# Fetching 24 of the 832 chunks of each of three graph layers row by row from SyncE and ScalarE instead of by GpSimd's indirect gather

**Trace summary.** The page is one execution under the profiler, slowest core; times in us unless marked ns, Lnnn a source line. Parts: engine busy times, 40 slices in busy tenths (PEclk is TensorE's granted clock), DMA queues, the critical chain, the costliest instruction groups (busy, mean ns, idle before and its releaser), DMA issues.

```text
span 5881.5 us, 48712 instructions
## 1 busy us (share of the span) xinstructions
PE 3861.4 (66%) x14645; PEld 2728.6 (46%) x14646; DVE 2582.0 (44%) x6892; ACT 1011.5 (17%) x2877; POOL 3369.5 (57%) x3534
## 2 busy tenths in 40 slices
PE   5675565666665555588986555555655555567999
PEld 5664443445443433355654333333533333355666
DVE  6767665665444444444443322222422222233434
ACT  6814333333000000022221000000300000014121
POOL 0055777775677777720017777777477777743222
PEclk9998777777667777798996777777877777777999
DMA  2154333333333333310013333333333333334221
GB/s 65 36 139 121 107 106 107 107 106 102 106 103 105 105 105 105 105 31 28 19 36 103 104 105 105 105 105 100 100 105 105 105 105 105 105 97 144 68 98 52
DMA packets 281241, 552.97 MB, mean 94 GB/s; under 512 B 86322, under 2 KB 167075, under 8 KB 280977
## 3 DMA queue, kind: packets, MB, share of 16 engines
q0 software_dynamic: 168496, 457.67, 27.0%
q1 hardware_dynamic: 106214, 85.77, 4.8%
q10 hardware_dynamic: 6268, 6.40, 0.4%
HBM read 490.90 MB, written 61.69 MB: 94 GB/s over the span
## 4 chain that ended last, share of the span: by engine, by line
POOL 50%; PE 22%; issue 18%; DVE 4%; ACT 4%; DMA 2%; DVEq 0%; SPq 0%; POOLq 0%; ACTq 0%
POOL WORK L564 50%; PE PSA L971 4%; PE PSA L961 4%; PE PSA L851 3%; PE PSA L863 3%; ACT ACC L1002 2%; DMA WORK<-tab,SRC 1%; PE PSA L682 1%; PE PSA L774 1%; PE PSA L688 1%; PE PSA L926 1%; PE PSA L761 1%; PE PSA L791 1%; PE PSA L803 1%; PE PSA L728 1%
## 5 line engine op out<-in xcount | busy, mean ns | idle before, releaser
L564 POOL DMA_INDIRECT WORK<-tab,SRC x3284 | 3125.4, 952 | 1969.4 <-issue 981.1
L728 PE MATMUL PSA<-WORK,XIN 128*128 128x256 f32 x3984 | 1453.0, 529 | 1088.2 <-DMA WORK<-tab,SRC 841.8
L728 PEld LDWEIGHTS PSA<-WORK,XIN 128*128 128x128 f32 x3984 | 998.1, 262 | 1540.6 <-DMA WORK<-tab,SRC 1006.7
L1454 DVE TENSOR_TENSOR ACC<-ACC,PSA 64x256 f32 x1664 | 696.5, 419 | 2097.1 <-PE PSA L728 2079.1
L728 PE MATMUL PSA<-WORK,XT 128*128 128x256 f32 x2584 | 932.4, 524 | 666.8 <-DMA WORK<-tab,SRC 521.4
L728 PEld LDWEIGHTS PSA<-WORK,XT 128*128 128x128 f32 x2584 | 640.9, 260 | 959.4 <-DMA WORK<-tab,SRC 658.4
L1042 ACT ACTIVATE WORK<-PSA 128x256 f32<-128x256 f32 x147 | 54.8, 377 | 2169.6 <-PE PSA L761 2169.1
L1427 DVE TENSOR_TENSOR XIN<-PSA,DST 128x512 f32<-128x512 f32 x378 | 256.7, 680 | 2.4 <-DVE PSA L1438 1.8
L971 PE MATMUL PSA<-ACC,WORK 128*128 128x256 f32 (+1 forms) x1024 | 223.2, 380 | 6.1 <-ACT WORK L1238 6.1
L961 PE MATMUL PSA<-WORK,ACC 128*128 128x489 f32 (+1 forms) x512 | 214.1, 579 | 5.1 <-ACT WORK L1228 5.1
L682 PE MATMUL PSA<-ACC 128*64 128x98 f32 x1664 | 161.8, 250 | 79.8 <-ACT ACC L1002 79.8
(11 more groups left out here) (282 smaller groups left out, 3413.4 us busy)
## 6 DMA issues: line engine op xcount, KB each, us to landing
WORK<-tab,SRC POOLq DMA_INDIRECT x3284, 2.8
ACC<-in_L_ffn_w SPq DMA_DIRECT2D x16, 1024.0 KB
tab<-WORK SPq DMA_DIRECT2D x98, 128.0 KB, 1.9
tab<-ACC SPq DMA_DIRECT2D x98, 128.0 KB, 1.8
slots_x<-FILL SPq DMA_DIRECT2D x4, 2080.0 KB
ACC<-slots_x SPq DMA_DIRECT2D x8, 910.0 KB
before_y<-X SPq DMA_DIRECT2D x7, 896.0 KB, 4.3
X<-in_x ACTq DMA_DIRECT2D x1, 6144.0 KB
```

The costliest lines, as they stand in the source:

```text
L564: po.indirect_dma_start(out=rows[:, 0:width], out_offset=None, in_=tab[:, :], in_offset=bass.IndirectOffsetOnAxis(ap=SRC[:, c:c + 1].bitca ...
L728: last = pe.matmul(PS[h][:, 0:D], chosen[:, j * P:(j + 1) * P], rows[:, 0:D], start=(j == 0), stop=(j == Q - 1))
L1454: return ve.tensor_tensor(rows, rows, PS[h][half, 0:D], ALU.add)
```

**Starting point.**

| what | value |
|---|---|
| median time of 3 runs | 5881.52 us (5873.44 to 5884.64) |
| time of the profiled execution | 5883.16 us |
| its span in the trace | 5881.5 us |
| mean granted clock of TensorE | 0.808 |
| busy: GpSimd, TensorE, VectorE, ScalarE | 57%, 66%, 44%, 17% |
| indirect gathers of GpSimd, line 564 | 3284 into the ring, 44 into X |

**Computes.**

```python
def _gcn_layer(x, W, b, src, dst, norm, n_nodes):
    xt = x @ W
    msg = xt[src] * norm[:, None]
    agg = jax.ops.segment_sum(msg, dst, num_segments=n_nodes)
    return jax.nn.relu(agg + b)
...
def gcn_conv(h, W, b):
    m = (h @ W)[src] * norm[:, None]
    return jax.ops.segment_sum(m, dst, num_segments=n) + b
...
x = x + _L0_gnn_ref(...)      # layers 0 and 1
x = x + _L0_ffn_ref(...)      # two of eight experts, on every node
x = x + _L1_gnn_ref(...)      # layers 2 and 3
x = x + _L1_ffn_ref(...)      # one of eight experts for each node
```

**Change tried.** In layers 1, 2 and 3 the fourth chunk of groups 16, 33, ..., 203 is fetched by SyncE and that of groups 19, 36, ..., 206 by ScalarE, 12 chunks for each engine and layer. For these chunks GpSimd issues no gather. The engine first loads the chunks' node numbers to partition 0 with 12 DMAs; for each chunk it then loads 128 node numbers into registers, 32 at a time, issues 128 DMAs of one row, each with an address from a register, into a side buffer (two for each engine), and waits until all have landed before the next chunk. TensorE waits for three gathers in the ring and for the side buffer in such a group. Semaphores that had been done with by then count the rows. In layer 2 ScalarE's 49 additions of a bias are spread between its chunks.

```diff
@@ -18,6 +18,7 @@
 ROW1 = D + 4
 Q = 4
 RS_ = 8
+SIDE_G, SIDE_STEP, SIDE_N = (16, 19), 17, 12
 PX = (NT - 1) * D // (Q * ROW1)
 PXT = -(-PX * Q * ROW1 // D)
 NB = -(-NE // (P * P))
@@ -203,6 +204,10 @@
         DEGROW = DIB[0:2, :]
         assert RS_ * Q * ROW1 + NPW <= 14912
+        S0 = RS_ * Q * ROW1
+        SIDE = [[WORK[:, S0 + (2 * e + b) * D:S0 + (2 * e + b + 1) * D] for b in range(2)] for e in range(2)]
+        SIDX = [WORK[0:1, S0 + 4 * D + e * SIDE_N * P:S0 + 4 * D + (e + 1) * SIDE_N * P].bitcast(i32) for e in range(2)]
+
         WB, WC = WBC[:, 0:KC * D], WBC[:, KC * D:2 * KC * D]
         REL = WBC[:, 0:EC]
         DOX = NRM[0:LOW, 0:HIGH * 4]
...
@@ -323,6 +329,9 @@
         s_dv = sem("vector_steps")
         dve = Count(s_dv)
+        s_side = ((s_metad, s_metal, s_cst), (s_e, s_cld, s_dost))
+        side_base = [[n + 16 * SIDE_N for n in counts] for counts in ((32, 16, 16), (144, 16, 16))]
+
         block = ctx.enter_context(nc.Block())
@@ -345,13 +354,38 @@
             return g - RS_ if in_x(layer, g) else turn_of(layer, g) % RS_
         def rows_of(layer, g):
-            return (ROWS_X if in_x(layer, g) else ROWS)[slot_of(layer, g) * Q:(slot_of(layer, g) + 1) * Q]
+            rows = (ROWS_X if in_x(layer, g) else ROWS)[slot_of(layer, g) * Q:(slot_of(layer, g) + 1) * Q]
+            if side_of(layer, g) is not None:
+                e, j = side_of(layer, g)
+                rows = rows[0:Q - 1] + [SIDE[e][j % 2]]
+            return rows
+
+        def side_of(layer, g):
+
+            for e, first in enumerate(SIDE_G):
+                if layer and g >= first and (g - first) % SIDE_STEP == 0 and (g - first) // SIDE_STEP < SIDE_N:
+                    return e, (g - first) // SIDE_STEP
+            return None
+
+        def on_pool(layer, g):
+            return Q if side_of(layer, g) is None else Q - 1
+
+        landed_of = {}
+        landed = [0] * RS_
+        for layer in range(4):
+            for g in range(NGR):
+                if not in_x(layer, g):
+                    landed[slot_of(layer, g)] += 16 * on_pool(layer, g)
+                    landed_of[layer, g] = landed[slot_of(layer, g)]
         def wait_rows(engine, layer, g):
             if in_x(layer, g):
                 engine.wait_ge(s_rx[slot_of(layer, g)], 16 * Q)
             else:
-                engine.wait_ge(s_row[slot_of(layer, g)], 16 * Q * (turn_of(layer, g) // RS_ + 1))
+                engine.wait_ge(s_row[slot_of(layer, g)], landed_of[layer, g])
+                if side_of(layer, g) is not None:
+                    e, j = side_of(layer, g)
+                    engine.wait_ge(s_side[e][layer - 1], side_base[e][layer - 1] + 16 * P * (j + 1))
         def per_tile(v, width):
             return v.rearrange("p (t a) -> p t a", a=1).to_broadcast([P, NT, width])
@@ -399,6 +433,28 @@
         def slot_d(t):
             return PS[3 + t % 3][:, 0:D]
+
+        def side_indices(engine, e, layer):
+
+            for j in range(SIDE_N):
+                c = Q * (SIDE_G[e] + SIDE_STEP * j) + Q - 1
+                engine.dma_start(SIDX[e][:, j * P:(j + 1) * P],
+                                 src[c * P:(c + 1) * P].rearrange("(a p) -> a p", a=1)).then_inc(s_side[e][layer - 1], 16)
+            engine.wait_ge(s_side[e][layer - 1], side_base[e][layer - 1])
+
+        def side_chunk(engine, kind, e, layer, tab, j):
+
+            if j >= 2:
+                engine.wait_ge(s_p, NGR * layer + SIDE_G[e] + SIDE_STEP * (j - 2) + 1)
+            for q in range(P // 32):
+                _, nodes = nc.values_load_multi_w_load_instructions(
+                    SIDX[e][0:1, j * P + 32 * q:j * P + 32 * (q + 1)], engines=(kind,), min_val=0, max_val=N - 1,
+                    skip_runtime_bounds_check_because="node numbers of the edges")
+                for r, node in enumerate(nodes):
+                    p = 32 * q + r
+                    engine.dma_start(SIDE[e][j % 2][p:p + 1, :], tab[bass.ds(node, 1), :])\
+                        .then_inc(s_side[e][layer - 1], 16)
+            engine.wait_ge(s_side[e][layer - 1], side_base[e][layer - 1] + 16 * P * (j + 1))
         @block.sync
         def _(sp):
@@ -475,7 +531,9 @@
                 sp.dma_start(sb_t.rearrange("p (k d) -> p k d", k=KC),
                              dr.rearrange("(k p) d -> p k d", p=P)).then_inc(s_w, 16)
             store_table(TAB2, tab2)
-
+            side_indices(sp, 0, 1)
+            for j in range(SIDE_N):
+                side_chunk(sp, ENG.SP, 0, 1, tab2, j)
             sp.wait_ge(s_ex, 1)
             _, chosen = nc.values_load_multi_w_load_instructions(
@@ -499,7 +557,13 @@
                 sp.dma_start(sb_t[:, :], dr.rearrange("(a d) -> a d", a=1).to_broadcast([P, D])).then_inc(s_w2, 16)
             store_table(TAB3, tab3)
+            side_indices(sp, 0, 2)
+            for j in range(SIDE_N):
+                side_chunk(sp, ENG.SP, 0, 2, tab3, j)
             store_table(TAB4, tab4)
+            side_indices(sp, 0, 3)
+            for j in range(SIDE_N):
+                side_chunk(sp, ENG.SP, 0, 3, tab4, j)
             def load_expert(e):
@@ -559,7 +623,7 @@
                     if m >= RS_ and not in_x(layer, g):
                         po.wait_ge(s_free, 4 + (m - RS_ if m < 2 * RS_ else m - RS_ + PX) + 1)
                     landed = (s_rx if in_x(layer, g) else s_row)[slot_of(layer, g)]
-                    for k, rows in enumerate(rows_of(layer, g)):
+                    for k, rows in enumerate(rows_of(layer, g)[0:on_pool(layer, g)]):
                         c = Q * g + k
                         po.indirect_dma_start(
                             out=rows[:, 0:width], out_offset=None, in_=tab[:, :],
@@ -1078,6 +1142,11 @@
                     ac.wait_ge(s_stg, NT * TAB2 + U * (i - 1))
                 ac.activation(stage(t), TU[:, t % U * D:(t % U + 1) * D], ACT.Relu).then_inc(s_put, 1)
+            ac.wait_ge(s_stg, NT * (TAB2 + 1))
+            side_indices(ac, 1, 1)
+            for j in range(SIDE_N):
+                side_chunk(ac, ENG.Activation, 1, 1, tab2, j)
+
             ac.wait_ge(s_par, 144)
             def copy_batch(i):
                 if i >= 2:
@@ -1147,10 +1216,14 @@
             deviation_of_tiles(NI + 1, BK, U)
             deviation_of_batch(NI - 1, 1)
-            for t in range(NT):
-                ac.wait_ge(s_xn, t + 1)
-                x_t = X[:, t * D:(t + 1) * D]
-                ac.activation(x_t, x_t, ACT.Identity, bias=NMR[:, t:t + 1]).then_inc(s_xb, 1)
+            ac.wait_ge(s_stg, NT * (TAB3 + 1))
+            side_indices(ac, 1, 2)
+            for j in range(SIDE_N):
+                side_chunk(ac, ENG.Activation, 1, 2, tab3, j)
+                for t in range(5 * j, min(5 * (j + 1), NT)):
+                    ac.wait_ge(s_xn, t + 1)
+                    x_t = X[:, t * D:(t + 1) * D]
+                    ac.activation(x_t, x_t, ACT.Identity, bias=NMR[:, t:t + 1]).then_inc(s_xb, 1)
             def lengths(i):
                 for u in range(U):
@@ -1174,6 +1247,11 @@
                 if i + 1 < NI:
                     lengths(i + 1)
                 stage_scaled(i)
+            ac.wait_ge(s_stg, NT * (TAB4 + 1))
+            side_indices(ac, 1, 3)
+            for j in range(SIDE_N):
+                side_chunk(ac, ENG.Activation, 1, 3, tab4, j)
+
             def copy_last(t):
                 if t >= BK:
                     ac.wait_ge(s_u6, t - BK + 1)
```

More of the change, by code:

```diff
@@ L259, in gnn_ffn @@
         s_pad, s_const = sem("pads_set"), sem("constants_ready")
-        s_x, s_e, s_w, s_par = sem("x_loaded"), sem("edges_loaded"), sem("weights_loaded"), sem("parameters_loaded")
+        s_x, s_e, s_w, s_par = sem("x_loaded"), sem("edges_loaded_then_scalar_rows_1"), sem("weights_loaded"), sem("parameters_loaded")
         s_ef, s_et, s_es = sem("edges_as_floats"), sem("edges_transposed"), sem("edge_columns_ready")
-        s_meta, s_metad, s_metal = sem("chunk_ends_ready"), sem("chunk_ends_stored"), sem("chunk_ends_loaded")
+        s_meta, s_metad, s_metal = (sem("chunk_ends_ready"), sem("chunk_ends_stored_then_sync_rows_1"),
+                                    sem("chunk_ends_loaded_then_sync_rows_2"))
         s_hh, s_hs, s_hw, s_hp = (sem("high_source_onehots"), sem("source_onehots"),
@@ L268, in gnn_ffn @@
         s_din, s_dib, s_dibd = sem("incoming_degrees_ready"), sem("degree_rows_summed"), sem("degree_rows_ready")
-        s_cst, s_cld = sem("counts_stored"), sem("count_columns_loaded")
+        s_cst, s_cld = sem("counts_stored_then_sync_rows_3"), sem("count_columns_loaded_then_scalar_rows_2")
         s_ewo, s_nmx = sem("weights_and_ones"), sem("negative_means_ready")
-        s_dost, s_accz, s_zf = sem("degree_column_stored"), sem("sums_cleared"), sem("slots_cleared")
+        s_dost, s_accz, s_zf = sem("degree_column_stored_then_scalar_rows_3"), sem("sums_cleared"), sem("slots_cleared")
         s_sz = sem("first_sums_cleared")
```

**Estimate beforehand.** GpSimd's gathers were taken to bound layers 1 to 3; 72 fewer at 1.254 us give 90 us, taken as 87 for late first chunks, with the added fetches hidden: 5795 us, range 5783 to 5940.

**Outcome.** The edit saved 1.5% of the run time.

| | before | after |
|---|---|---|
| median | 5880.94 us (5872.63 to 5887.67, 8 runs) | 5788.02 us (5784.21 to 5796.50, 7 runs) |
| ratio to before | 1 | 0.9845 (95% interval 0.9834 to 0.9857) |
| span of the profiled execution | 5881.5 us | 5783.3 us |
| indirect gathers of GpSimd into the ring | 3284 | 3212 |

The change made the kernel 92.9 us faster by the medians (84 to 98 us by the interval), as forecast (5795 us, range 5783 to 5940).

A forecast was written before the change was run, and what follows sets the result against it.

The forecast's parts named there:

- What bounds the layers: Layers 1 to 3: GpSimd's gathers bound the kernel, one every 1.25 us (0.95 busy, 0.30 issue), no wait for TensorE.
- The size: GpSimd in layers 1 to 3: 24 gathers fewer in each, 72 x 1.254 = 90 us off, taken as 87.
- late first chunks: First side chunk of a layer, with 80 us before its use, may land late; gain taken as 87 of 90 us.
- The price of a row: SyncE's and ScalarE's one-row DMAs: 0.45 to 0.58 us a row, 58 to 74 us for a chunk of 128.
- The rows behind it: Earlier trace's transfers: register-addressed, 0.58 us apart (0.37 to 0.41 issue, 0.18 register work); one-partition, issued in 0.25 to 0.32.
- the 5 to 12 us allowed: Side chunk on SyncE or ScalarE: allowance for loading 128 registers and the landing; no row priced the loads.
- the estimated 63 to 86: Whole side chunk on SyncE or ScalarE, us, against 83 us of gathers between chunks: fits in most of this range.
- The other side: Side chunks bind layers 1 to 3: row 0.70 us, chunk 92 us, layer 80 us longer, about 6120 us; slower: chance 0.25.
- a small lateness: Side chunks landing slightly after TensorE comes to them: taken up by the ring of eight groups.

**Why the prediction was right.**

The main cause of the 92.9 us: GpSimd's stream of indirect gathers bounds layers 1 to 3, and each layer has 24 gathers fewer, each worth its pitch of 1.25 us. The three streams became 30.8, 31.8 and 30.1 us shorter in the trace, 92.7 in all. With the 72 gathers left out and no fetch in their place the kernel's ratio to before was 0.9842 (0.9826 to 0.9858), that of the change 0.9845 (0.9834 to 0.9857); with the row fetch added and all gathers kept it was 1.0001 (0.9991 to 1.0010). So the missing gathers are the gain, and their replacement costs no more than the 6 us or so that the last interval leaves open.

- **What bounds the layers.** The prediction put it on GpSimd. It was read from the chain of waits (GpSimd and issue, 68%) and from a timeline in which gathers follow each other with no wait. That held, though TensorE was busier in sum (66% against 57%): in layer 1 TensorE waited 208 times for a gather to land, 442 us in all, and of its 22% of the chain only about 1% lies on the matmuls of the gathered rows.
- **The size.** 72 x 1.254 = 90 us were expected, less 3 for late first chunks. No wait of TensorE for a side chunk shows in the trace, and 92.9 came. That this lies so near 90 is in part luck, since the interval of the gain is 84 to 98 us. With 36 chunks moved, SyncE's alone, 44.9 us came off (ratio 0.9925).
- **The price of a row.** It was put at 0.45 to 0.58 us from transfers of other shapes, and measured 0.415, outside that range. The rows behind it, 0.25 us of issue and 0.18 between two, give 0.43 at the least and not 0.45, and the issue of a one-row DMA took only 0.22 us (ScalarE 0.23). The register loads took 2.12 us for 32 numbers, 8.5 us a chunk, which with the landing's 2 is in the upper part of the 5 to 12 us allowed. The prediction said that nothing priced these loads, but the trace before had some: 8 numbers in 0.60 us on VectorE, which makes 9.5 us for 128. A chunk came to 64 us, inside the estimated 63 to 86 only at its lower edge, because a row priced too high and loads priced on the low side made up for each other in part.
- **The risk.** The other side was a chunk that takes longer than the 83 us of gathers between two of an engine. It didn't come about: SyncE waited 19.7 us at a time for its buffer to be free, and even the first chunk of a layer was issued 18.6 us or more before TensorE began its group. So it was not tested whether the ring of eight groups takes up a small lateness, as the prediction held. But the mechanism is real. With the same 72 chunks moved at every 10th group, 48 us apart, the kernel took 6149.13 us against 5870.18 before on that chip: 12 x 62 us of SyncE's work in each layer ran so far behind that TensorE waited 38 us on average for each of its chunks from the third on, and GpSimd 387 us in all for slots of the ring instead of 24. By the number of gathers alone that kernel would have been as fast as the change.
- **Contention.** With the rows beside the gathers the busy share of the core's 16 DMA engines in layer 1 went from 0.36 to 0.37, and the gather's pitch stayed at 1.25 us. Of such a move the Trainium skill (DMA: Bandwidth & Descriptors, "Issuing engines are not separate DMA queues") says that it only saves the sequencer's time to initiate, usually small beside the transfer. The first half agrees with these runs; the second is the other way round here, since 0.95 + 0.30 us of issuing a gather was the bound while the DMA engines stood at 0.36.

**What to carry to other kernels.**

Where one engine's issuing of DMAs bounds a stage, as here, a DMA given to an idle engine can be worth the bound engine's whole pitch, even if the idle engine needs fifty times as long for the same rows (64 us against 1.25). Work out the idle engine's time for one portion, with its register loads and the landing, and space the portions farther apart than that: 64 us in a gap of 83 was free, 64 in 48 cost more than the whole gain. An addition without the removal, and a removal without the addition, settle with two runs what a trade of this kind costs on each side.

**What the runs showed of the hardware.**

- A DMA of one 1 KB row with its address from a register held SyncE's queue for 0.22 us and ScalarE's for 0.23; rows followed each other after 0.415 and 0.401 us, both queues at once, beside GpSimd's gathers. The register instructions before a row took 0.07 us of that.
- Loading 32 registers from SBUF took 2.02 to 2.30 us on SyncE and 2.13 to 2.41 on ScalarE, about 66 to 70 ns a number. The Trainium skill (DMA: Bandwidth & Descriptors, "Latency and other measured facts") gives a floor of about 0.6 us for such a load. These traces have shorter ones: in the kernel after, a load of one number took 0.48 us on ScalarE's queue and 0.30 to 0.31 us (medians) on those of GpSimd, TensorE and VectorE. A load of two took 0.64 us on SyncE, one of eight 0.60 us on VectorE.
- 9216 more DMAs left GpSimd's gathers at 0.95 us busy and 1.25 us apart.
